# A graph-diffusion kernel with its state divided by a per-row gate, transposed rows of the adjacency matrix taken from loads, and the small work of VectorE and GpSimd dealt out anew

## The diff under test

- The state is kept as h / gate. The adjacency rows N = adj + diag((1 - dt)/gate - 1) take the place of L; M = diag(gate) N is L. L squared transposed is scaled by the gate of its rows as it leaves its bank, the forcing rows and the bias are divided by the gate, and the output is multiplied by it at the end.
- Block columns 1 to 3 of L are no longer transposed by TensorE: the host hands over the transposed rows 1 to 3 as well, and they are loaded (three loads of 256 KB). Rows 1 to 3 are loaded without their first block (192 KB each), which ScalarE copies from the first column. Column 0 is still transposed on the chip.
- GpSimd adds the diagonal to six of the blocks; the first is VectorE's. The chain of the normalisation goes from GpSimd to VectorE. VectorE's sums of C (36 as before) are put in another order.
- On TensorE the fc matrix times the upper powers of R and the bias rows move behind L squared and the transposes of the first batch.
- The matmul operands are declared first, with five unused stretches ("gaps") between them, so they lie at other SBUF addresses.

```diff
-FR_READ = (4, 14)
-C_COMPLETE = (26, 36)
...
+FR_READ = (4, 8)
+C_COMPLETE = (24, 36)
+E_MOST = 1e20
+GAPS = (136, 232, 272, 200, 216)
...
+
+        gaps = [sb("gap0", [P, GAPS[0]])]
+        N_hi, N_lo = pair("N", [P, T, N])
+        MT_hi, MT_lo = pair("MT", [P, T, N])
+        gaps.append(sb("gap1", [P, GAPS[1]]))
+        L2T_hi, L2T_lo = pair("L2T", [P, T, N])
+        gaps.append(sb("gap2", [P, GAPS[2]]))
+        C_hi, C_lo = pair("C", [P, 2, GIANT, P])
+        gaps.append(sb("gap3", [P, GAPS[3]]))
+        x0_hi, x0_lo = pair("x0", [P, NB, T, D])
+        gaps.append(sb("gap4", [P, GAPS[4]]))
+        x0T_hi, x0T_lo = pair("x0T", [P, NB, N])
+        ZT_hi, ZT_lo = pair("ZT", [P, NB, N])
+        S_hi, S_lo = zip(*(pair(f"S{n}", [P, T, NB, D]) for n in range(2)))
+
         xs = sb("xs", [P, NB, T, D])
-        adj_sb = sb("adj_sb", [P, T * T, P])
+
+        N0_sb = sb("N0_sb", [P, 2 * T - 1, P])
+        N_sb = sb("N_sb", [P, T - 1, N])
...
             sp.dma_start(cols[:], columns).then_inc(cols_in, 16)
-            sp.dma_start(adj_sb[:, 0:T, :], adj_column0).then_inc(shell_in[0], 16)
-            sp.dma_start(adj_sb[:, T:2 * T - 1, :], adj_row0).then_inc(row_in, 16)
-            sp.dma_start(mats[:], matrices).then_inc(mats_in, 16)
-            for s in range(1, T):
-                lo, hi = shell_start[s], shell_start[s] + len(shells[s])
-                sp.dma_start(adj_sb[:, lo:hi, :], adj_shells[s]).then_inc(shell_in[s], 16)
+            sp.dma_start(N0_sb[:, 0:T], adj_column0).then_inc(column_in, 16)
+            sp.dma_start(N0_sb[:, T:], adj_row0).then_inc(row_in, 16)
+            sp.dma_start(fc_sb, fc_w).then_inc(fc_in, 16)
+            for k in range(1, T - 1):
+                sp.dma_start(NT_sb[:, k - 1], adjT_rows[k]).then_inc(adjT_in[k], 16)
+                sp.dma_start(N_sb[:, k - 1, P:], adj_rows[k]).then_inc(adj_in[k], 16)
             for b in range(NB):
                 sp.dma_start(xs[:, b], x_rows[b]).then_inc(x_in[b], 16)
+            sp.dma_start(NT_sb[:, T - 2], adjT_rows[T - 1]).then_inc(adjT_in[T - 1], 16)
+            sp.dma_start(N_sb[:, T - 2, P:], adj_rows[T - 1]).then_inc(adj_in[T - 1], 16)
             sp.dma_start(b_rows[:], fc_b.partition_broadcast(P)).then_inc(b_in, 16)
+            sp.dma_start(fcT, fc_wT).then_inc(fcT_in, 16)
...
+            pool.wait_ge(diag_set, 1)
+            for k in range(1, T):
+                nc.gpsimd.tensor_tensor(diag_blocks[:, k - 1, :], ident[:], diag[:, k:k + 1].to_broadcast([P, P]),
+                                        ALU.mult).then_inc(diag_blocks_set, 1)
+
+            def add_diag(rows, k, landed, ready):
+                own = slice(k * P, (k + 1) * P)
+                pool.wait_ge(landed[k], 16)
+                nc.gpsimd.tensor_tensor(rows[:, k - 1, own], rows[:, k - 1, own], diag_blocks[:, k - 1, :],
+                                        ALU.add).then_inc(ready[k], 1)
+
+            pool.wait_ge(diag_blocks_set, T - 1)
+            for k in range(1, T):
+                add_diag(NT_sb, k, adjT_in, NT_ready)
+                add_diag(N_sb, k, adj_in, N_ready)
+
             pool.wait_ge(gate_set, 1)
-            for s in range(T):
-                nc.gpsimd.tensor_tensor(diag_blocks[:, s, :], ident[:], diag[:, s:s + 1].to_broadcast([P, P]),
-                                        ALU.mult).then_inc(diag_set, 1)
-
-            pool.wait_ge(ln_chain, 1)
-            nc.gpsimd.tensor_tensor(halves[:], stats[:, :, 1:3], stats[:, :, 4:6], ALU.add)
-            nc.gpsimd.tensor_tensor(apart[:], stats[:, :, 1], stats[:, :, 4], ALU.subtract).then_inc(ln_chain, 1)
-            pool.wait_ge(ln_chain, 2)
...
-            pool.wait_ge(ln_chain, 10)
-            nc.gpsimd.tensor_tensor(rstd[:], newton[:], rstd0[:], ALU.mult).then_inc(ln_chain, 1)
+            pool.wait_ge(b_in, 16)
+            for t in range(T):
+                nc.gpsimd.tensor_tensor(b_ungated[:, t, :], b_rows[:], ungate[:, t:t + 1].to_broadcast([P, P]),
+                                        ALU.mult).then_inc(b_ungated_set, 1)
 
...
-                nc.gpsimd.tensor_tensor(xq[:, t], q[:, t, :, GIANT - 1, :], xs[:, :, t, :], ALU.add).then_inc(xq_set, 1)
+                nc.gpsimd.tensor_scalar(gated_q[:, t], q[:, t, :, GIANT - 1, :], gate[:, t:t + 1], 1.0, ALU.mult,
+                                        ALU.mult).then_inc(gated_q_set, 1)
+                pool.wait_ge(gated_q_set, t + 1)
+                nc.gpsimd.tensor_tensor(xq[:, t], gated_q[:, t], xs[:, :, t, :], ALU.add).then_inc(xq_set, 1)
...
-                nc.scalar.activation(L_hi[:, k], L[:, k], ACT.Copy, accum_out=u_col[:, k:k + 1]).then_inc(L_hi_set, 1)
-
-            def lt_high(k):
-                act.wait_ge(LT_done, k + 1)
-                nc.scalar.activation(LT_hi[:, k, :], ps_st[k % 2][:], ACT.Copy).then_inc(LT_hi_set, 1)
+            def column_to_rows():
+                act.wait_ge(column_in, 16)
+                nc.scalar.activation(N_sb[:, :, 0:P], N0_sb[:, 0:T - 1, :], ACT.Copy).then_inc(column_copied, 1)
+
+            def n_high(k):
+
+                if k:
+                    act.wait_ge(column_copied, 1)
+                    act.wait_ge(N_ready[k], 1)
+                    rows = N_sb[:, k - 1]
+                else:
+                    act.wait_ge(N_ready[0], 1)
+                    act.wait_ge(row_in, 16)
+                    rows = N0_sb[:, T - 1:].rearrange("p t d -> p (t d)")
+                nc.scalar.activation(N_hi[:, k], rows, ACT.Copy, accum_out=u_col[:, k:k + 1]).then_inc(N_hi_set, 1)
+
+            def mt_high(k):
+
+                act.wait_ge(gate_set, 1)
+                act.wait_ge(NT_ready[k], 1)
+                nc.scalar.activation(MT_hi[:, k], NT_sb[:, k - 1], ACT.Copy, scale=gate[:, k:k + 1]).then_inc(MT_hi_set, 1)
...
+                nc.scalar.activation(L2T_hi[:, m, :], ps_acc[m][:], ACT.Copy, scale=gate[:, m:m + 1]).then_inc(L2T_hi_set, 1)
 
...
 
-            l_column(0)
+            column_to_rows()
...
-            lt_high(1)
+            act.wait_ge(gate_set, 1)
+            act.wait_ge(NT0_done, 1)
+            nc.scalar.activation(MT_hi[:, 0], ps_st[0][:], ACT.Copy, scale=gate[:, 0:1]).then_inc(MT_hi_set, 1)
+            n_high(0)
             act.wait_ge(R_done, 4)
             nc.scalar.activation(R[:, 5:9, :], ps_tp[1][:], ACT.Copy).then_inc(R_set, 1)
-            l_column(2)
-            l_row(2)
-            l_high(2)
-            lt_high(2)
-            l_high(3)
-            act.wait_ge(ln_chain, 6)
-            nc.scalar.activation(std[:], var_eps[:], ACT.Sqrt).then_inc(std_set, 1)
-            lt_high(3)
+            for k in range(1, T):
+                mt_high(k)
+                n_high(k)
+            act.wait_ge(eps_set, 1)
+            act.wait_ge(spread_set, 1)
+            nc.scalar.activation(std[:], spread[:], ACT.Sqrt, scale=0.25, bias=eps[:]).then_inc(std_set, 1)
+            act.wait_ge(minus_mean_set, 1)
             for t in range(T):
                 nc.scalar.activation(centered[:, t, :], xs[:, 1, t, :], ACT.Identity,
                                      bias=minus_mean[:, T + t:T + t + 1]).then_inc(centered_set, 1)
             for t in range(T):
                 act.wait_ge(centered_set, t + 1)
                 if t == 0:
-                    act.wait_ge(ln_chain, 11)
+                    act.wait_ge(rstd_set, 1)
                 ins = nc.scalar.activation(normed[:, 1, t, :], centered[:, t, :], ACT.Copy, scale=rstd[:, T + t:T + t + 1])
             ins.then_inc(normed1_set, 1)
+            x0_high(0)
+            x0T_whole(0)
             b_rows_whole()
-            x0T_whole(0)
-            x0T_high(0)
             x0T_whole(1)
-            x0T_high(1)
-            x0_high(0)
             x0_high(1)
             l2_high(0)
+            first_s_high(0)
             l2_high(1)
-            first_s_high(0)
+            first_s_high(1)
             l2_high(2)
-            first_s_high(1)
             l2_high(3)
+            x0T_high(0)
             z_high(0)
+            x0T_high(1)
+            z_high(1)
+            act.wait_ge(G_set, 16)
+
+            def ungate_g(t):
+                nc.scalar.activation(B[:, t].rearrange("p (j d) -> p j d", d=D), G[:, :, 1, :], ACT.Copy,
+                                     scale=ungate[:, t:t + 1]).then_inc(G_ungated_set, 1)
+
+            ungate_g(0)
+            ungate_g(1)
             act.wait_ge(C_chain, C_COMPLETE[0])
             nc.scalar.activation(C_hi[:, 0], C[:, 0], ACT.Copy).then_inc(C_hi_set, 1)
-            z_high(1)
             act.wait_ge(C_chain, C_COMPLETE[1])
             nc.scalar.activation(C_hi[:, 1], C[:, 1], ACT.Copy).then_inc(C_hi_set, 1)
+            ungate_g(2)
+            ungate_g(3)
             for s in range(GIANT - 1):
...
+            def transpose_n0():
+
+                pe.wait_ge(ident_set, 1)
+                pe.wait_ge(column_in, 16)
+                for r in range(1, T):
```

(210 more changed lines are left out.)

113 lines of the change are left out of this document (23 added, 90 removed).

## The program it belongs to

```python
h = relu(layernorm(x))                       # over the features
x0 = h
h = einsum('bnd,ed->bne', h, fc_w) + fc_b
g = sigmoid(alpha)[:, None]                  # one value per node
w_eff = w * clip(d, 0, 1) @ w.T
for _ in range(8):                           # dt = 1/8
    ax = einsum('nm,bmd->bnd', adj, h)
    h = h + dt * (g * 0.5 * (ax - h) + h @ w_eff - h + x0)
return x + h
```

## Baseline

| what | value |
|---|---|
| median of 3 runs | 68.97 us (68.65 to 69.06) |
| profiled execution, its own time | 68.73 us |
| its span | 66.9 us (cores 66.3 to 66.9) |
| PE busy | 63.4 us, 95% |
| DVE busy | 49.3 us, 74% |
| ACT busy | 26.9 us, 40% |
| POOL busy | 9.5 us, 14% |
| HBM read, written | 2.36 MB, 0.53 MB |

### Its profile

How to read it: one execution, slowest core, us unless ns; L and a number is a source line. 1 busy time by engine, 2 the same in 40 slices (tenths; PEclk the granted TensorE clock), 3 DMA queues, 4 the chain that set the end, 5 groups by cost and what they waited for, 6 DMA issues and landing times.

```text
span 66.9 us, 1145 instructions; the slowest of 8 cores (66.3 to 66.9 us)
## 1 busy us (share of the span) xinstructions
PE 63.4 (95%) x404; PEld 54.6 (82%) x404; DVE 49.3 (74%) x138; ACT 26.9 (40%) x61; POOL 9.5 (14%) x36
## 2 busy tenths in 40 slices
PE   5999999999999999999999999999999999999940
PEld 5986448778848898888999878888899999999930
DVE  0427759998999999999999908998792860890550
ACT  5771449964947993950603000221020630440000
POOL 4380000285400000000000000444040000000000
PEclk9999999999999999999999999999999999999999
DMA  0768960000000092000000000000000000000062
GB/s 0 200 102 263 287 221 25 0 10 0 5 0 2 5 242 71 0 0 0 0 10 0 0 0 0 0 0 0 0 0 0 0 10 0 0 0 0 0 211 102
DMA packets 2177, 2.96 MB, mean 44 GB/s; under 512 B 244, under 2 KB 1532, under 8 KB 2172
## 3 DMA queue, kind: packets, MB, share of 16 engines
q1 hardware_dynamic: 2172, 2.89, 15.1%
HBM read 2.36 MB, written 0.53 MB: 43 GB/s over the span
## 4 chain that ended last, share of the span: by engine, by line
PE 81%; DMA 10%; SPq 2%; DVE 1%; issue 1%
PE ps_acc L367 11%; PE ps_acc L366 11%; PE ps_acc L365 11%; DMA adj_sb<-adj_shell 10%; PE ps_tp L365 6%; PE ps_tp L367 5%; PE ps_tp L366 5%; PE ps_acc L412 4%; PE ps_acc L415 4%; PE ps_st L367 4%; PE ps_st L365 4%; PE ps_st L366 4%; PE ps_acc L407 3%; PE ps_tp L450 3%; PE ps_st L399 2%; PE ps_st L428 2%
## 5 line engine op out<-in xcount | busy, mean ns | idle before, releaser
L305 ACT ACTIVATE S_hi<-S 128x256 fp32r<-128x256 f32 x12 | 5.0, 418 | 18.9 <-DVE S L666 18.9
L365 PE MATMUL ps_acc<-S_hi,L2T_hi 128*128 128x256 f32 x32 | 8.9, 277 | 0.0
L366 PE MATMUL ps_acc<-S_lo,L2T_hi 128*128 128x256 f32 x32 | 8.9, 277 | 0.0
L367 PE MATMUL ps_acc<-S_hi,L2T_lo 128*128 128x256 f32 x32 | 8.9, 277 | 0.0
L567 DVE TENSOR_TENSOR S_lo<-S,S_hi 128x256 fp32r<-128x256 f32 (+1 forms) x14 | 6.9, 507 | 0.3 <-ACT S_hi L305 0.3
L239 POOL TENSOR_TENSOR xq<-q,xs 128x256 f32<-128x256 f32 x4 | 3.0, 738 | 28.9 <-DVE q L656 28.9
L366 PEld LDWEIGHTS ps_acc<-S_lo,L2T_hi 128*128 128x128 f32 x32 | 6.0, 188 | 0.0
L365 PEld LDWEIGHTS ps_acc<-S_hi,L2T_hi 128*128 128x128 f32 x32 | 6.0, 188 | 0.0
L367 PEld LDWEIGHTS ps_acc<-S_hi,L2T_lo 128*128 128x128 f32 x32 | 6.0, 188 | 0.0
L690 DVE SCALAR_TENSOR_TENSOR C<-R,C 128x128 f32<-128x128 f32 x25 | 5.6, 283 | 0.1
L371 PE MATMUL ps_acc<-const-bfloat16-1.0 128*128 128x128 bf16 x36 | 4.3, 299 | 0.8 <-PEq L827 0.8
(11 more groups left out here) (149 smaller groups left out, 162.9 us busy)
## 6 DMA issues: line engine op xcount, KB each, us to landing
xs<-x_rows SPq DMA_DIRECT2D x2, 256.0 KB, 6.7
G<-b_kept SPq DMA_DIRECT2D x1, 512.0 KB, 4.4
out<-y SPq DMA_DIRECT2D x4, 128.0 KB, 1.9
adj_sb<-adj_shell SPq DMA_DIRECT2D x1, 320.0 KB, 6.7
adj_sb<-adj_column SPq DMA_DIRECT2D x1, 256.0 KB, 2.6
adj_sb<-adj_row SPq DMA_DIRECT2D x1, 192.0 KB, 4.5
adj_sb<-adj_shell SPq DMA_DIRECT2D x1, 192.0 KB, 6.7
mats<-matrices SPq DMA_DIRECT2D x1, 128.0 KB, 5.6
```

Of the source, the lines that this page charges most:

```text
L305: nc.scalar.activation(S_hi[(s + 1) % 2][:, t], S[:, t], ACT.Copy).then_inc(S_hi_set, 1)
L365: nc.tensor.matmul(o, a[0], b[0], start=start, stop=False)
L366: nc.tensor.matmul(o, a[0], b[1], start=False, stop=False)
L367: return nc.tensor.matmul(o, a[1], b[0], start=False, stop=stop)
```

## On the chip

Change in run time: +1.2%.

The changed kernel took 69.81 us, median of 4 runs (69.64 to 70.18), against 68.98 us for the kernel before: ratio 1.0118, 95% interval 1.0074 to 1.0162. It is slower by 1.2%. The profiled execution took 70.18 us, the longest of the four; its cores took 67.4 to 68.4 us, those of the other three 67.0 to 68.1, so what the trace shows as lost may be somewhat more than usual. In some executions of most kernels here one or a few cores run about 2 us longer than the rest: ratios leave these out, and where such a trace is read, it is for pauses and spacings alone.

A forecast was written before the change was run, and what follows sets the result against it. TensorE, 95% busy, was taken as the bound: 2.0 us gained up to q of Z, 0.7 lost waiting for C_lo, net 1.3, less 0.1 for normalisation delays; 68.97 - 1.2 = 67.8 us, range 66.6 to 68.9.

The forecast's parts named there:

- TensorE bounds the kernel and gains what it no longer does: 2.0 us up to q.: TensorE, 95% busy, without the L transposes and the wait ahead: reaches q of Z at 37.6 instead of 39.62 us.
- The three groups of transposes: Three groups of four L transposes leave TensorE: 0.66, 0.49 and 0.44 us, 1.6 us together.
- The wait of 0.6 us: TensorE's gap after the first four L matmuls, until 9.89 us, when the loaded blocks are scaled; about 0.6 us, removed.
- The new loads land before they are wanted.: Some 0.75 MB more is loaded, each part wanted later than it should land; first matmuls start perhaps 0.2 us later.
- VectorE's long stretch holds the same work, takes 17.3 us and ends near 38.3.: VectorE, sums of C to last C_lo: opens about 21.0 us behind the fc product; TensorE waits 0.7 us for C_lo.
- Steps and output keep their length.: The steps and the output at the end take as long as before: no change in time.
- The strongest way to the other side.: Added loads and normalisation behind VectorE's low parts hold TensorE 1.5 us around 18 us, VectorE's stretch slips equally: 69.2 us.

The follow-up runs named there:

- the four kernels without a pause: The kernel before; it with the new addresses, ratio 0.9986; the changed kernel with 14 sums of C moved, 0.9948; that with the old addresses too, 0.9949.

## Looking back

### Why the prediction was wrong

The forecast was 67.8 us (66.6 to 68.9), faster; the kernel took 69.81 us, 1.2% slower than before. The main cause is that VectorE's queue delivers the last C_lo (the low part of the polynomials, which the forcing terms q need) 1.5 us too late, since its long stretch of sums and low parts now opens only when TensorE has made the fc product behind L squared, and that TensorE, after it has stood still there, runs the 144 matmuls of steps 1 to 3 4% slower at an unchanged granted clock. With 14 of the 36 sums of C moved into VectorE's idle stretches, and nothing else, both are gone: the pause of 1.53 us and the 0.60 us of slow steps vanish, and the kernel takes 0.995 of the time before (0.990 to 0.999) instead of 1.012. That is still 0.8 us above the forecast, as the gain on TensorE was itself put too high. Measured on the traced spans, the gain on TensorE fell 0.94 us short, the pause was 0.83 us longer than forecast, and 0.94 us behind it (q 0.10, steps 0.60, output 0.24) was not in the sum at all. These are the steps of the prediction:

- *TensorE bounds the kernel and gains what it no longer does: 2.0 us up to q.* Right in kind, half the size: 1.06 us (mean of 8 cores). The three groups of transposes were priced nearly right, at 1.59 us; without them and the waits ahead of them TensorE is 1.38 us ahead. The wait of 0.6 us priced beside them was hardly there: 0.28 us on the slowest core, the one that was read, and under 0.01 on the others. It came from taking 0.95 us for the first four matmuls of L squared, which took 1.33. The first of them started 0.41 us later instead of 0.2. The work between L squared and Z, with the transposes of x now in two groups, took 0.33 us longer, which the sum did not have. Against this, the matmuls of L squared took 0.38 us less: their mean spacing fell from 231 to 227 ns, and fewer of them are held up at a restart. So at Z: -1.38 + 0.41 + 0.33 - 0.38 = -1.02.
- *The new loads land before they are wanted.* Right on all cores but one. On the slowest core the rows N of tile 2 landed at 11.57 us, and VectorE idled 1.17 us ahead of their low part; there the normalised x also came 0.2 us too late for TensorE. On six of the other cores VectorE did not wait there and on the seventh 0.12 us, and their transposes of x follow L squared without a wait. Their pause ahead of q of Z is the same, so the loads do not make it.
- *VectorE's long stretch holds the same work, takes 17.3 us and ends near 38.3.* This step turned the gain into a loss. The 32 sums were counted rightly (the low parts are 14 in both kernels, where 12 were named), but on the slowest core the stretch opened at 21.48 and not at 21.0, since the fc product stands behind L squared and four transposes of x, and it ended at 39.6. It took 18.1 us on every core, because it waited 0.4 us for the first state's product and because the four low parts of L squared, now with the gate as a factor, take 0.66 us each of the queue and not 0.60; the rest is small waits. TensorE would have reached q of Z 16.6 us after the opening, on every core. So the pause was 1.53 us, where 0.7 was forecast. VectorE had been idle for 0.8 to 1.9 us before the stretch opened.
- *Steps and output keep their length.* Wrong, by 0.60 and 0.24 us. Steps 1 to 3 took 16.84 us instead of 16.24 because matmuls of 256 columns started every 117.8 ns instead of 113.3. The SBUF addresses do not do it: with those of the kernel before put back, the changed kernel took 69.90 us, six cores slow and two not. The divided state does not do it: with the sums moved, the same data run at 113.3 ns everywhere. The pause does: put into the kernel before, by needless operations on VectorE ahead of the last C_lo, it made five of eight cores run at 117.8 ns, with 1.1 us of pause as with 0.1. The output operation of VectorE took 0.48 us instead of 0.42, the rest of the 0.24 is mostly the store.
- *The strongest way to the other side.* It named the added loads and VectorE's queue, as a delay of TensorE by 1.5 us near 18 us, 69.2 us in all. The queue it was, but the loads had no part in it, and TensorE was held up at 38 us and not at 18; that 69.2 lies near the measured 69.81 is luck.

What stays open is what decides between the two paces. All 8 cores of the changed kernel were slow behind the pause, 6 of 8 with the old addresses and 5 of 8 in each kernel with an added pause, each counted in one execution; in the four kernels without a pause none of 32 was slow in steps 1 to 3, but in one kernel one core ran step 0 slowly ahead of any pause. Cores with the same program and pauses of 1.10 and 1.11 us differ, some slow and some fast. Also open is the later last store in the kernel with the long added pause.

### What to carry to other kernels

When work leaves the bounding engine, look at the next queue at the point where the two meet: here VectorE had 3 us to spare at C_lo, TensorE arrived 1 us sooner, and VectorE 3 us later. Both ran from the fc product to that point, so their difference, 18.1 us against 16.6, was the same on every core, whenever its loads landed. Independent work (here sums that need only early inputs) belongs ahead of such a point, into the wait for it, and only as much as the wait holds on every core: five sums put where just one core had waited cost part of the gain again. The chain of the slowest core shows one core's story, so compare the others before a wait in it is called the cause. And a small pause of TensorE can cost more than its length, so leave a margin at every point where it could stand still.

### What the hardware showed that was not expected

- **Two paces of TensorE at one granted clock.** With PEclk at 1.00, the same 256-column matmul starts every 113.3 ns or every 117.8 ns, and holds the pace for 144 matmuls, or 108 against 104 in 12 us. The Trainium skill, page "TensorE: Matmul & The Clock Gate", section "Wait — 56ns, not 53.3ns?", states a spacing of N / 2.4 GHz plus about 2.5 ns for warm back-to-back matmuls, which for 256 columns would be an estimate of 109.2 ns. No stage of these kernels, with 4-byte operands and a weight load for each matmul, reached that; the measured 113.3 and 117.8 decide here. The 512-column matmuls of L squared settle at 226.7 ns after at most about ten in a row; in the kernel before, where transposes stand between their groups, they start 231 ns apart in the mean.
- **GpSimd and VectorE hold each other up, and the one that starts first keeps its time.** GpSimd's diagonal add took 0.46 us beside a VectorE operation that reads PSUM (at 8.09). It also took 0.46 us when it started just ahead of one with all its operands in SBUF (at 8.53); then the VectorE operation took 0.96 us instead of 0.68. Started behind such an operation (at 11.64), the add took 0.93 us and the VectorE operation its usual 0.74. The lines of the changed kernel's timeline (start us, us):

```profile
7.90 0.75 DVE L583 SCALAR_TENSOR_TENSOR MT_lo<-ps_st,gate,MT_hi 128x512 fp32r<-128x512 f32 x1 [1.90 <-ACT MT_hi L330]
8.09 0.46 POOL L234 TENSOR_TENSOR NT_sb<-NT_sb,diag_blocks 128x128 f32<-128x128 f32 x1 [3.46 <-DMA NT_sb<-adjT_rows]
8.53 0.46 POOL L234 TENSOR_TENSOR N_sb<-N_sb,diag_blocks 128x128 f32<-128x128 f32 x1
8.57 0.96 DVE L577 TENSOR_TENSOR N_lo<-N_sb,N_hi 128x512 fp32r<-128x512 f32 x1
11.51 0.74 DVE L583 SCALAR_TENSOR_TENSOR MT_lo<-NT_sb,gate,MT_hi 128x512 fp32r<-128x512 f32 x1
11.64 0.93 POOL L234 TENSOR_TENSOR N_sb<-N_sb,diag_blocks 128x128 f32<-128x128 f32 x1 [1.66 <-DMA N_sb<-adj_rows]
```

  These 0.3 to 0.5 us are no part of the pause, which is as long on the cores where nothing waited for these adds. The Trainium skill, page "SBUF — State Buffer", section "SBUF: two separate sides", states that within the engines only the port pair shared by VectorE and GpSimd causes contention; the trace agrees, with the operations above.
